# A turned branch on TensorE, and the halves of the gated tiles made by other engines

## The diff under test

On TensorE the condition is turned, so that `ffn(False)` is the body of the If and `ffn(True)` that of the Else. In the gated part the high half is made by ScalarE as a copy, behind the silu of the next tile (behind the same tile's own for tile 2 of batch 0 and the very last); VectorE makes the low half one tile late by a subtraction; Pool makes neither, and keeps one half of the layernorm output and the residual sums of batch 0.

```diff
--- before.py
+++ after.py
@@ -415,13 +415,6 @@
                 pool.tensor_tensor(act_lo[:, 0, b * T:(b + 1) * T], h_full[:, 0, :],
                                    act_hi[:, 0, b * T:(b + 1) * T].bitcast(F32), ALU.subtract).then_inc(h_lo_ready[0], 1)
 
-            def gate_up_low(b, m):
-
-                i = b * MC + m
-                pool.wait_ge(gu_hi_ready, i + 1)
-                pool.tensor_tensor(gu_lo[b][:, m, :], gu_ring[:, i % RING, :], gu_hi[b][:, m, :].bitcast(F32),
-                                   ALU.subtract).then_inc(gu_lo_ready, 1)
-
             def add_residual(b, t):
                 n = b * NT + t
                 pool.wait_ge(y_scaled, n + 1)
@@ -447,8 +440,6 @@
             rstd_of(1, 1)
             for b in range(B):
                 for m in range(MC):
-                    if m < MC - 1:
-                        gate_up_low(b, m)
                     if (b, m) == (0, H1_AT):
                         h_low(1, 1)
                     if b == 1 and m >= MC - NT:
@@ -536,6 +527,12 @@
                 r = rows(m)
                 last = act.activation(silu_ring[r, i % RING, :], ps("gate", b, m)[r, :], ACT.Silu, scale=sgT[r, m:m + 1])
                 last.then_inc(silu_ready, 1)
+
+            def gate_up_high(b, m):
+
+                r = rows(m)
+                act.wait_ge(gu_ready, b * MC + m + 1)
+                act.activation(gu_hi[b][r, m, :], gu_ring[r, (b * MC + m) % RING, :], ACT.Copy).then_inc(gu_hi_ready, 1)
 
             def ffn_out(j):
                 hi_of(ffn_hi_ready, ffn_T(ffn_hi, j), "ffnT", j)
@@ -584,6 +581,10 @@
                     silu_out(b, m)
                     if (b, m) == (0, 0):
                         normalise(1, 1)
+                    if (b, m) != (0, 0) and (b, m) != (0, H1_AT + 1):
+                        gate_up_high(*divmod(b * MC + m - 1, MC))
+                    if (b, m) in ((0, H1_AT), (B - 1, MC - 1)):
+                        gate_up_high(b, m)
                     if (b, m) == (0, H1_AT):
                         h_out(1, 1)
 
@@ -779,10 +780,16 @@
                 last = dve.scalar_tensor_tensor(gu_ring[r, i % RING, :], up, suT[r, m:m + 1], silu_ring[r, i % RING, :],
                                                 ALU.mult, ALU.mult)
                 last.then_inc(gu_ready, 1)
-                dve.wait_ge(gu_ready, i + 1)
-                dve.tensor_copy(gu_hi[b][r, m, :], gu_ring[r, i % RING, :]).then_inc(gu_hi_ready, 1)
-                if m == MC - 1:
-                    dve.wait_ge(gu_hi_ready, i + 1)
+
+            def gate_up_low(b, m):
+
+                r = rows(m)
+                i = b * MC + m
+                dve.wait_ge(gu_hi_ready, i + 1)
+                if m < MC - 1:
+                    dve.tensor_tensor(gu_lo[b][:, m, :], gu_ring[:, i % RING, :], gu_hi[b][:, m, :].bitcast(F32),
+                                      ALU.subtract).then_inc(gu_lo_ready, 1)
+                else:
                     dve.tensor_tensor(gu_hi[b][TAIL:P, m, :], gu_ring[r, i % RING, :], gu_hi[b][r, m, :].bitcast(F32),
                                       ALU.subtract).then_inc(gu_last_low_ready, 1)
 
@@ -857,6 +864,10 @@
                     gate_up(b, m)
                     if (b, m) == (0, H1_AT):
                         h_split(1, 1)
+                    if (b, m) != (0, 0):
+                        gate_up_low(*divmod(b * MC + m - 1, MC))
+                    if (b, m) == (B - 1, MC - 1):
+                        gate_up_low(b, m)
                     if b == 1 and m >= MC - NT:
                         output(0, m - (MC - NT))
             for t in range(NT):
@@ -1146,10 +1157,10 @@
             for p in range(NT // 2):
                 out_project(1, p)
             pe.wait_ge(ffn_hi_ready, 2 * FW // PIECE)
-            with pe.If(wide > 0):
+            with pe.If(wide < 1):
+                ffn(False)
+            with pe.Else():
                 ffn(True)
-            with pe.Else():
-                ffn(False)
 
 
 # ---- launch: one core; inputs and outputs as the reference has them ----
```

## What the kernel has to compute

```python
def _qlinear(x, wq, scale):
    W = (wq.astype(jnp.float32) - 128.0) * scale[:, None]
    return jnp.einsum('bsd,hd->bsh', x, W)

gate = jax.nn.silu(_qlinear(x, wq_gate, s_gate))       # 704 hidden columns
up = _qlinear(x, wq_up, s_up)
ffn = _qlinear(gate * up, wq_down, s_down)
# around it:
h = _layernorm(x) * (1 + cb) + sb
x = x + gb * ffn
```

## The kernel as it stood

| | |
|---|---|
| time, median of 3 runs | 93.14 us (92.89 to 93.19) |
| profiled execution | 92.76 us, span 90.8 us |
| TensorE (PE) busy | 80.6 us, 89% of the span |
| VectorE (DVE) busy | 70.3 us, 77% |
| ScalarE (ACT) busy | 47.9 us, 53% |
| Pool busy | 36.2 us, 40% |
| share of the chain that ended last | PE 65%, DVE 13%, DMA 6%, ACT 5%, issue 5% |
| instruction queue q8 | 6 packets, 0.10 MB |

### Profiler output for the unedited kernel

How to read it: one execution, slowest core, us unless ns; L and a number is a source line. 1 busy time by engine, 2 the same in 40 slices (tenths; PEclk the granted TensorE clock), 3 DMA queues, 4 the chain that set the end, 5 groups by cost and what they waited for, 6 DMA issues and landing times.

```text
span 90.8 us, 1579 instructions
## 1 busy us (share of the span) xinstructions
PE 80.6 (89%) x545; PEld 69.9 (77%) x545; DVE 70.3 (77%) x167; ACT 47.9 (53%) x96; POOL 36.2 (40%) x47
## 2 busy tenths in 40 slices
PE   5947698999789999989999994999999999999960
PEld 5935566586478989969989893888888899899950
DVE  2357899969795375979999499499999999748680
ACT  1304493895867888993249994565633232320000
POOL 6021050928999000000004050456928168994300
PEclk9999999999999999999999999999999999999997
DMA  1899999990000000000000000000000000013142
GB/s 27 222 343 372 410 367 307 316 247 0 0 0 4 4 0 0 0 0 7 0 0 0 0 7 7 0 7 0 0 4 0 0 0 0 0 61 112 46 165 85
DMA packets 7945, 7.08 MB, mean 78 GB/s; under 512 B 2944, under 2 KB 6912, under 8 KB 7936
## 3 DMA queue, kind: packets, MB, share of 16 engines
q1 hardware_dynamic: 7392, 6.96, 24.4%
q10 hardware_dynamic: 544, 0.00, 0.3%
HBM read 5.91 MB, written 1.05 MB: 77 GB/s over the span
## 4 chain that ended last, share of the span: by engine, by line
PE 65%; DVE 13%; DMA 6%; ACT 5%; issue 5%; SPq 2%; POOL 1%; ACTq 0%
PE bank L871 25%; PE bank L1024 22%; PE bank L1062 6%; DMA wm<-in_L_wmod 6%; PE bank L881 4%; PE bank L912 3%; DVE act_lo L648 2%; ACT exp_ring L487 2%; DVE k_tok L696 2%; DVE stats L606 1%; PE bank L889 1%; DVE xn L727 1%; ACT inc_ring L488 1%; POOL rstd L400 1%; SPq L338 1%
## 5 line engine op out<-in xcount | busy, mean ns | idle before, releaser
L422 POOL TENSOR_TENSOR work<-inc_ring,work 128x512 fp32r<-128x512 f32 x10 | 13.0, 1300 | 8.0 <-DVE work L783 8.0
L537 ACT ACTIVATE exp_ring<-bank,sgT 128x512 f32<-128x512 f32 (+1 forms) x12 | 8.2, 685 | 14.9 <-PE bank L1024 10.8
L400 POOL TENSOR_TENSOR rstd<-var_eps,neg_half 128x4 f32<-128x4 f32 x4 | 4.1, 1016 | 27.2 <-DVE var_eps L615 27.2
L1024 PE MATMUL bank<-act_hi,ffn_hi 128*128 128x512 f32 x44 | 13.5, 396 | 1.3 <-issue 1.3
L1024 PE MATMUL bank<-act_lo,ffn_hi 128*128 128x512 f32 x44 | 13.3, 391 | 0.0
L779 DVE SCALAR_TENSOR_TENSOR inc_ring<-bank,suT,exp_ring 128x512 f32<-128x512 f32 (+1 forms) x12 | 9.0, 747 | 2.0 <-ACT exp_ring L537 1.3
L871 PE MATMUL bank<-work,act_hi 128*128 128x256 f32 (+1 forms) x48 | 10.4, 325 | 0.1
L1024 PEld LDWEIGHTS bank<-act_hi,ffn_hi 128*128 128x128 f32 x44 | 7.9, 188 | 2.9 <-issue 1.5
L415 POOL TENSOR_TENSOR act_lo<-h_full,act_hi 128x512 fp32r<-128x512 f32 x4 | 6.0, 1488 | 10.4 <-ACT h_full L517 10.4
L1024 PEld LDWEIGHTS bank<-act_lo,ffn_hi 128*128 128x128 f32 x44 | 8.3, 188 | 1.8
L783 DVE CAST work<-inc_ring 128x512 fp32r<-128x512 f32 (+1 forms) x12 | 8.2, 681 | 0.4
(11 more groups left out here) (97 smaller groups left out, 169.7 us busy)
## 6 DMA issues: line engine op xcount, KB each, us to landing
x_tok<-in_L_attn_x SPq DMA_DIRECT2D x4, 256.0 KB, 4.5
wm<-in_L_wmod SPq DMA_DIRECT2D x1, 1024.0 KB, 7.8
out<-qT SPq DMA_DIRECT2D x8, 128.0 KB, 1.8
w_int<-in_L_ffn_wq_down SPq DMA_DIRECT2D x1, 704.0 KB, 9.1
w_int<-in_L_ffn_wq_gate SPq DMA_DIRECT2D x1, 640.0 KB, 9.6
w_int<-in_L_ffn_wq_up SPq DMA_DIRECT2D x1, 640.0 KB, 10.3
wm<-in_L_wmod SPq DMA_DIRECT2D x2, 256.0 KB, 5.0
w_nat<-in_L_attn_Wk SPq DMA_DIRECT2D x1, 256.0 KB, 4.4
```

Of the source, the lines that this page charges most:

```text
L422: pool.tensor_tensor(gu_lo[b][:, m, :], gu_ring[:, i % RING, :], gu_hi[b][:, m, :].bitcast(F32), ALU.subtract).then_inc(gu_lo_ready, 1)
L537: last = act.activation(silu_ring[r, i % RING, :], ps("gate", b, m)[r, :], ACT.Silu, scale=sgT[r, m:m + 1])
L1024: last = pe.matmul(ps(name, b, m)[:, :], up_weight(weight, names.index(name), k, m), act[:, k, tok], start=step is steps[0], stop=step is ...
```

## Measured

The edit saved 0.94% of the run time.

The changed kernel takes 92.47 us, median of 8 runs (92.23 to 94.54), against 93.16 us (92.89 to 93.35, 8 runs): ratio 0.9906, 95% interval 0.9877 to 0.9934, a gain of 0.6 to 1.1 us. Some executions are over 1.5% slower than the fastest of the same kernel; the ratios, and the times of the kernel before that stand with the experiments, leave these out, so a ratio need not be the quotient of two medians. The profiled execution of the changed kernel took 93.93 us, and at its end the output queue waits 2.8 us for the last transfer, where it waits 1.4 us in the trace of before; so nothing behind VectorE's last instruction, at about 88.6 us, is read from this trace.

The account below looks back on a forecast made before the run. The prediction took TensorE's matmuls, never idle from 55.85 us to the last product, to bound the kernel: 93.14 us less about 1.1 (branch) plus about 0.1 (late low halves) gives 92.15 us, range 91.75 to 92.8.

Parts of the forecast that it names:

- the branch: On TensorE ahead of the first gate matmul: turning it removes most of 1.31 us, a gain of 1.0 to 1.2 us.
- the late low halves: Batch 0's last and batch 1's fifth tile, low half one tile late: 0 to 0.3 us taken back for both.
- the 1.31 us of idle time: TensorE's "issue" piece ahead of the first gate matmul, taken as the branch to far code; 0.1 to 0.3 us left.
- The loads of the engines: Gated tiles: VectorE about 1.43 us, ScalarE some 1.3 us a tile, both under the 1.83 us TensorE takes.
- the chain through silu, product, copy and low half: Ahead of the first down product: ends only 0.7 to 0.8 us earlier, TensorE about 1.2 us, nearly using up 0.57 us slack.
- the second part: New split on ScalarE, VectorE and Pool: work moved off TensorE's path; nothing gained directly without Pool's pass.

## Looking back

### Why the prediction came out in its range, and which term was off

The forecast was 92.15 us within 91.75 to 92.8; the kernel takes 92.47 us. That it lies inside the range is in part luck, since two terms were off in opposite directions: the branch gave 1.46 us and not 1.0 to 1.2, and the late low halves took back about 1.0 us and not 0 to 0.3.

**Main cause.** The turned branch takes 1.46 us off TensorE's way to the gate products, counted from the first output projection product of batch 1; but the low halves of the gated tiles, which VectorE now makes one tile late, take back most of it: 0.78 us of waiting ahead of the first down product, and 0.2 us inside the last down stage. With the last low half of batch 0 put ahead of the next tile's product on VectorE, and nothing else, the wait of 0.78 us was gone and the ratio to the kernel before went from 0.9906 to 0.983. The 0.2 us were not tried by themselves: they stand in every trace with the new split of the work (5.48 or 5.49 us for the last down stage, 5.29 us in the others), and in three of them TensorE goes on 0.05 us after the fifth tile's low half of batch 1 has ended.

**The branch was read rightly.** The prediction took the 1.31 us of idle time ahead of the gate products to be the jump to code far off, and expected most of it to go, with 0.1 to 0.3 us left. Nothing is left, and the gain is larger than the 1.0 to 1.2 us forecast: the first gate matmul starts 2.84 us after the output projection began, where it was 4.30 us. That distance is the cause is shown by the kernel before with the body that the jump goes over cut to its 36 transposes: the jump was still taken, and the gate products began after 2.91 us. The Trainium skill, "Runtime: NRT & Kernel Launch", section "Instruction fetch mechanics", says that code is fetched ahead only in sequence, and that a taken branch out of the loaded window waits for a fetch. By that rule a jump that stays in the window waits for none, and the trace agrees (2.91 against 4.30 us). But no 16 KB instruction packet in the trace of before falls into the idle piece (they move near 53.3, 56.4 and 60.1 us), so that the time is spent on a fetch is not shown; the runs show that it goes with the length of the jump.

**The loads of the engines were read rightly.** Expected were about 1.43 us a tile on VectorE and 1.3 us on ScalarE; measured 0.750 + 0.682 and 0.678 + 0.628 us. Both lie under the 1.83 us that TensorE takes for a tile, so neither limits it by its load.

**The step that failed is the price of the late low halves.** The prediction named both places, batch 0's last low half and batch 1's fifth tile, and allowed 0 to 0.3 us for the two; they cost 0.78 + 0.2 us. It had TensorE arrive about 1.2 us earlier and the chain through silu, product, copy and low half end 0.7 to 0.8 us earlier. Counted from the output projection, TensorE's lead was 1.46 us, and the last low half of batch 0 ended at 20.27 us before (71.82 less 51.55) and at 19.94 us after (71.72 less 51.78): 0.33 us. Two things hold it there. The chain starts from batch 1's layernorm, which the branch does not move: its normalisation on VectorE starts at 58.10 us before and 58.30 us after, 6.55 and 6.52 us behind the output projection. And VectorE spends the lead that it has won on the next tile's product: batch 1's first product starts at 70.25 us, where it started at 71.84 us before, and it now stands ahead of the low half that TensorE waits for, not behind it. The rows of before (start us, us, engine, line):

```profile
58.10 0.73 DVE L627 TENSOR_SCALAR xn<-x_tok,mean_var,rstd 128x256 f32<-128x256 f32 x2
...
71.84 0.75 DVE L779 SCALAR_TENSOR_TENSOR inc_ring<-bank,suT,exp_ring 128x512 f32<-128x512 f32 x1
```

The first holds without the new split too: with TensorE's branch turned and nothing else, the halves not late, TensorE still waited 0.51 us ahead of the first down product.

**Neither part alone gains what can be measured.** With only TensorE's branch turned, TensorE waited 0.30 us for a low half of the layernorm output, which took VectorE 1.67 us, and 0.51 us at the first down product; the ratio to the kernel before was 1.0056 (0.9978 to 1.0133). With only the new split of the work on ScalarE, VectorE and Pool, and the branch as before, the idle piece stayed, 1.41 us, the last down stage was 0.20 us longer, and the ratio was 1.0035 (0.9992 to 1.0078). The prediction called the second part a move off the path with no gain of its own; that held as long as the branch idled. Once the branch is turned it helps a little in the traces: the first down product starts 0.30 us earlier than with only the branch turned and the last one ends 0.11 us earlier, counted from the output projection. The ratios, 0.9906 against 1.0056, lie further apart than that; part of the difference lies outside the gated part (below).

**What stays open.** TensorE's lead over the kernel before is 1.46 us at the gate products, 0.62 us at the first down product and 0.27 us at the end of its products, while the runs show 0.6 to 1.1 us. The first loss is mostly the wait of 0.78 us. A wait costs more than its idle time, as products that follow each other without one overlap. The last pair of gate products ahead of the first down product, before and after the change (start us, us, engine, line):

```profile
71.94 0.62 PE L1024 MATMUL bank<-act_lo,ffn_hi 128*128 128x512 f32 x2
```
```profile
70.60 0.62 PE L1035 MATMUL bank<-act_lo,ffn_hi 128*128 128x512 f32 x2
```

Before, the first down product starts 0.45 us after the start of this pair (at 72.39 us), after the change 1.40 us (at 72.00 us): 0.95 us more, of which 0.11 us come back in the gate products, whose starts lie that much closer together. Of the second loss, 0.35 us, 0.2 us are those in the last down stage. The other 0.15 us lie between the first down product and that stage (10.17 us against 10.02 us); every other trace has 10.11 to 10.18 us there, also with the branch or the split of the work as before, so the trace of before may be the exception. The traced execution of before took 92.76 us, less than any of the eight timed ones (92.89 to 93.35), so some 0.4 us of the gain may lie in what that trace does not show; no run places it.

Why the kernel with only the branch turned takes 0.55 us more than the kernel before with the jumped-over body cut short (93.41 against 92.86 us) is not known either. Their traces put it ahead of the output projection (0.20 us) and into the wait for the last transfer (1.8 against 1.4 us), and cutting the Else, which is jumped over at the end, in the changed kernel won no time beyond its spread (92.60 against 92.73 us).

### What to carry to other kernels

An idle piece on an engine's path is worth at most the time until the next wait that it hid: before removing it, look for the producers on other engines whose results were ready with less slack than the piece is long, and shift those in the same change. When a result is made one step late to ease one engine, look at the last step before another engine's stage changes; there the delayed result belongs ahead of the next tile's work. Put the code that runs directly behind a branch, and the long body that does not run behind it.

### What was not expected of the hardware

Pool's subtraction slows VectorE next to it. In the timeline of the kernel before (start us, us, engine, line; in brackets the idle time before), the same cast takes 0.43 us with Pool idle and 0.97 us beside Pool's subtraction, and the subtraction of the layernorm output takes 1.67 us:

```profile
59.53 0.43 DVE L783 CAST work<-inc_ring 128x512 fp32r<-128x512 f32 x1
...
64.62 1.48 POOL L415 TENSOR_TENSOR act_lo<-h_full,act_hi 128x512 fp32r<-128x512 f32 x1
...
64.98 1.67 DVE L648 TENSOR_TENSOR act_lo<-h_full,act_hi 128x512 fp32r<-128x512 f32 x1
...
67.85 1.30 POOL L422 TENSOR_TENSOR work<-inc_ring,work 128x512 fp32r<-128x512 f32 x1 [1.75 <-DVE work L783]
68.46 0.97 DVE L783 CAST work<-inc_ring 128x512 fp32r<-128x512 f32 x1
```

In the changed kernel that subtraction takes 0.69 us:

```profile
63.72 0.69 DVE L649 TENSOR_TENSOR act_lo<-h_full,act_hi 128x512 fp32r<-128x512 f32 x1
```

In the rows of before, the cast from 68.46 us ends 0.28 us after Pool's subtraction (69.43 and 69.15 us). In the same trace two more casts, from 60.88 and 62.42 us, each end 0.28 us after the subtraction of Pool beside them (61.62 after 61.34 us, 63.28 after 63.00 us). The Trainium skill, "SBUF — State Buffer", section "Who interferes with whom", says that VectorE and GpSimd share one pair of ports, that a cast can take this pair, that the one that comes second then blocks for the whole instruction of the other, and that an instruction of VectorE with two inputs in SBUF contends with one of GpSimd that reads SBUF. The rows agree. ScalarE's copy and VectorE's subtraction, which stand beside each other in the changed kernel, take 0.62 to 0.64 and 0.68 us there. From tile to tile VectorE's products are then 1.56 us apart (67.14 to 68.70 us), where they were 1.78 us apart before (67.69 to 69.47 us); that this pace is due to the ports alone was not tried by itself.
